# First stage of a two-layer block: f16-half products, rotation on VectorE, unrolled steps

## The edit

Only the first stage is rewritten.

- Rows and weights are each split into an f16 high and an f16 low part, and each product is made of three f16 products (high by high, weights high by rows low, weights low by rows high), so 24 matmuls of 128x512 and 24 of 128x256 a step.
- GpSimd has no work here. VectorE multiplies by the gain, makes the products with cosine and sine over the whole row, and takes both the difference and the sum. ScalarE scales the rows by their inverse norm.
- After the transposes ScalarE writes the high part of all rows and VectorE the low part.
- x has three buffers. Steps alternate between the two images, so that one load of the cosine and sine table serves two steps. Waits on tables, weights, gain and identity are apart from each other, stores of queries and keys are issued as soon as they are made, and results are handed on in three parts.
- The loop is unrolled.

```diff
+    XB = 3
+    XS, WS = 4.0, 8.0
+    assert XS * WS == Q_SCALE == V_SCALE
+    N_STRIPS = 16 * across * fold
+
+    def tile_of(t):
+
+        return t % batches * (seq // TOK) + t // batches
 
...
-        w_sb = m.sb("w", [P, 2, 3 * C])
+        w_in = m.sb("w_in", [P, 2, 3 * C])
+        w_sb = m.sb("w", [P, 2, 2, 3 * C], F16)
         nw = m.sb("nw", [P, C])
         ident = m.sb("id", [P, P])
-        x_sb = m.sb("x", [P, 2, SUB, C])
+        x_sb = m.sb("x", [P, XB, SUB, C])
         rope_sb = m.sb("rope", [P, 2, 2, SUB, P])
         junk = m.sb("junk", [P, SUB, C])
...
+        ss = m.sb("ss", [P, SUB])
+        ms = m.sb("ms", [P, SUB])
+        sd = m.sb("sd", [P, SUB])
+        rs = m.sb("rs", [P, SUB])
+        xs = m.sb("xs", [P, SUB, C])
         xn = m.sb("xn", [P, SUB, C])
-        t_v = m.sb("t_v", [P, 2, SUB, P])
-        t_p = m.sb("t_p", [P, 2, SUB, P])
+        by_cos = m.sb("by_cos", [P, SUB, C])
+        by_sin = m.sb("by_sin", [P, SUB, C])
         h_sb = m.sb("h", [P, 2, SUB, C])
-        ht = m.sb("ht", [P, 2, 2, TOK])
+        ht = m.sb("ht", [P, 2, 2, 2, TOK], F16)
...
+            def load(t):
+                if t >= XB:
+                    sp.wait_ge(scaled, t - XB + 1)
+                sp.dma_start(x_sb[:, t % XB], rows(x, tile_of(t) * TOK)).then_inc(x_in[t % XB], 16)
...
+            def load_rope(k):
+                if k >= 2:
+                    sp.wait_ge(rotated, batches * (k - 1))
                 for a in range(2):
-                    sp.dma_start(rope_sb[:, par, a], rows(rope[a], pos)).then_inc(x_in[par], 16)
...
+            def store(t):
+                par, first = t % 2, tile_of(t) * TOK
+                sp.wait_ge(qk_lo, 3 * (t + 1))
+                for a in range(2):
+                    sp.dma_start(qk_t[a].rearrange("(m p) t -> p m t", p=P)[:, :, first:first + TOK], qk_o[:, par, a]
+                                 ).then_inc(qk_stored[par], 16)
...
+            load(0)
+            sp.dma_start(nw[:], spread(norm_w)).then_inc(nw_in, 16)
+            load_rope(0)
+            sp.dma_start(ident[:], identity).then_inc(id_in, 16)
+            sp.dma_start(w_in[:], w_qkv.rearrange("(k p) n -> p k n", p=P)).then_inc(w_loaded, 16)
+            load(1)
+            load(2)
+            load_rope(1)
+            for t in range(steps):
+                if t + XB < steps:
+                    load(t + XB)
+                if t % batches == 0 and t >= batches and t // batches + 1 < seq // TOK:
+                    load_rope(t // batches + 1)
+                if t == steps - 3:
+                    consts.load(sp)
+                store(t)
...
+            TERMS = [(a, b, c) for a, b in ((0, 0), (0, 1), (1, 0)) for c in range(2)]
+
...
+            def queries_keys(t):
+                pe.wait_ge(ht_made, t + 1)
+                for i in range(4):
+                    if t >= 1 and i < 3:
+                        pe.wait_ge(qk_lo, 3 * (t - 1) + i + 1)
+                    for n, (a, b, c) in enumerate(TERMS):
+                        mm = nc.tensor.matmul(qk_ps[:, i], w_sb[:, a, c, i * P:(i + 1) * P], ht[:, t % 2, b, c],
+                                              start=(n == 0), stop=(n == 5))
+                    if i != 2:
+                        mm.then_inc(qk_made, 1)
+
+            def values(t):
+                if t >= 1:
+                    pe.wait_ge(v_lo, t)
+                for k in range(SUB):
+                    for n, (a, b, c) in enumerate(TERMS):
+                        mm = nc.tensor.matmul(v_ps[:, k], ht[:, t % 2, b, c, k * P:(k + 1) * P], w_sb[:, a, c, 2 * C:3 * C],
+                                              start=(n == 0), stop=(n == 5))
+                mm.then_inc(v_made, 1)
+
...
+            pe.wait_ge(w_made, 1)
+            for t in range(steps):
+                if t + 1 < steps:
+                    transposes(t + 1)
+                queries_keys(t)
+                values(t)
...
+            def scale_rows(t):
+                act.wait_ge(inverted, t + 1)
+                if t >= 1:
+                    act.wait_ge(gained, t)
+                for k in range(SUB):
+                    op = nc.scalar.activation(xs[:, k], x_sb[:, t % XB, k], ACT.Copy, scale=rs[:, k:k + 1])
+                op.then_inc(scaled, 1)
+
+            def copy_rows(t):
+                act.wait_ge(turned, t + 1)
+                if t >= 2:
+                    act.wait_ge(v_made, t - 1)
+                nc.scalar.activation(ht[:, t % 2, 0], t_ps[:], ACT.Copy, scale=XS).then_inc(ht_hi, 1)
+
...
+            for t in range(-3, steps):
+                if 0 <= t + 1 < steps:
+                    copy_rows(t + 1)
+                if 0 <= t + 2 < steps:
+                    scale_rows(t + 2)
+                if t >= 0:
+                    queries_high(t)
+                if t + 3 < steps:
+                    squares(t + 3)
+                if t >= 0:
+                    values_high(t)
+                if t + 3 < steps:
+                    root(t + 3)
+                if t == -2:
+                    act.wait_ge(w_loaded, 16)
+                    nc.scalar.activation(w_sb[:, 0], w_in[:], ACT.Copy, scale=WS).then_inc(w_hi, 1)
...
+            def rotate(t):
+                tile = t // batches
+                dve.wait_ge(scaled, t + 1)
+                nc.vector.tensor_tensor(xn[:], xs[:], over_rows(nw), ALU.mult).then_inc(gained, 1)
+                dve.wait_ge(gained, t + 1)
+                if t % batches == 0:
+                    dve.wait_ge(rope_in[tile % 2], 32 * (tile // 2 + 1))
+                pairs = xn[:].rearrange("p k (c a) -> p k c a", a=2)
+                for out, a in ((by_cos, 0), (by_sin, 1)):
+                    turn = rope_sb[:, tile % 2, a].rearrange("p k (c o) -> p k c o", o=1).to_broadcast([P, SUB, P, 2])
+                    op = nc.vector.tensor_tensor(out[:].rearrange("p k (c a) -> p k c a", a=2), pairs, turn, ALU.mult)
+                op.then_inc(rotated, 1)
+                dve.wait_ge(rotated, t + 1)
+                if t >= 2:
+                    dve.wait_ge(turned, t - 1)
+                nc.vector.tensor_tensor(h_sb[:, t % 2, :, 0::2], by_cos[:, :, 0::2], by_sin[:, :, 1::2], ALU.subtract)
+                nc.vector.tensor_tensor(h_sb[:, t % 2, :, 1::2], by_cos[:, :, 1::2], by_sin[:, :, 0::2], ALU.add
+                                        ).then_inc(h_made, 1)
+
+            def rows_low(t):
+                dve.wait_ge(ht_hi, t + 1)
+                nc.vector.scalar_tensor_tensor(out=ht[:, t % 2, 1], in0=t_ps[:], scalar=XS, in1=ht[:, t % 2, 0],
+                                               op0=ALU.mult, op1=ALU.subtract).then_inc(ht_made, 1)
+
...
+            for t in range(-3, steps):
+                if 0 <= t + 1 < steps:
+                    rows_low(t + 1)
+                if 0 <= t + 2 < steps:
+                    rotate(t + 2)
+                if t >= 0:
+                    queries_low(t)
+                if t + 3 < steps:
+                    mean(t + 3)
+                if t >= 0:
+                    values_low(t)
+                if t + 3 < steps:
+                    invert(t + 3)
+                if t == -2:
+                    dve.wait_ge(w_hi, 1)
+                    nc.vector.scalar_tensor_tensor(out=w_sb[:, 1], in0=w_in[:], scalar=WS, in1=w_sb[:, 0], op0=ALU.mult,
+                                                   op1=ALU.subtract).then_inc(w_made, 1)
...
-        @block.gpsimd
-        def _(pool):
-            for s in (pool_step, odd_done):
-                pool.sem_inc(s, PRIME)
-
-            def step(t, par):
-                pool.wait_ge(normed, made(t))
-                ev, od = xn[:, :, 0::2], xn[:, :, 1::2]
-                nc.gpsimd.tensor_tensor(t_p[:, 0], ev, rope_sb[:, par, 1], ALU.mult)
-                nc.gpsimd.tensor_tensor(t_p[:, 1], od, rope_sb[:, par, 0], ALU.mult).then_inc(pool_step, 1)
-                pool.wait_ge(pool_step, made(t))
-                pool.wait_ge(turned, made_before(t, 2))
-                nc.gpsimd.tensor_tensor(h_sb[:, par, :, 1::2], t_p[:, 0], t_p[:, 1], ALU.add).then_inc(odd_done, 1)
-
...
```

More of the change, by code:

```diff
@@ L137, in qkv_phase @@
     steps = n_tok // TOK
+    batches = n_tok // seq
     across = TOK // (WIN_Y * WIN_X)
-    ROW_UP = Q_SCALE
     fold = P // cols
-    N_STORE = 16 * (2 + across * fold)
-    assert Q_SCALE == V_SCALE
+    XB = 3
[4 more added lines that the diff above has]
+        return t % batches * (seq // TOK) + t // batches
     def by_patch(tile):
@@ L173, in qkv_phase @@
         v_ps = m.psum("v_ps", [P, SUB, C])
[L175 to L193, removed]
+        id_in, nw_in, w_loaded = m.sem("id_in"), m.sem("nw_in"), m.sem("w_loaded")
+        x_in = [m.sem(f"x_in{p}") for p in range(XB)]
+        rope_in = [m.sem(f"rope_in{p}") for p in range(2)]
+        qk_stored = [m.sem(f"qk_stored{p}") for p in range(2)]
+        v_stored = [m.sem(f"v_stored{p}") for p in range(2)]
+        w_hi, w_made = m.sem("w_hi"), m.sem("w_made")
```

(170 more changed lines are left out.)

## The program it belongs to

```python
h = rope2d(rmsnorm(x, norm1_w))      # rmsnorm over 256 channels, then pairs (a, b) turned:
                                     # a*c - b*s, a*s + b*c; c, s by row (first half) or column
qkv = h @ w_qkv                      # (8192, 256) @ (256, 768)
qv, kv, vv = jnp.split(qkv, 3, axis=-1)
```

## Baseline

| what | value |
|---|---|
| median of 3 runs | 4911.6 us |
| profiled execution | 4914.82 us, span 4912.9 us |
| PE busy in the whole span | 4598.8 us (94%) |
| DVE busy | 3864.4 us (79%) |
| ACT busy | 3970.4 us (81%) |
| POOL busy | 661.9 us (13%) |
| first transposes of the first stage start at | 19.48 us |
| last VectorE operation of the first stage starts at, and takes | 228.13 us, 1.23 us |
| first TensorE operation of the window stage starts at | 251.92 us |
| issues of the cosine and sine table in 50 to 200 us | 24 of 256.0 KB |

### One profiled run, no edit

One profiled execution on the slowest core, in us unless ns is written; L12 is line 12 of the kernel. 1 busy time (PEld: TensorE's weight loads), 2 busy tenths in 40 slices (PEclk: granted clock), 3 DMA queues, 4 the chain that ended last, 5 costly groups with the idle time before them and its releaser, 6 DMA issues. The chain is left out here.

```text
span 4912.9 us, 111359 instructions
## 1 busy us (share of the span) xinstructions
PE 4598.8 (94%) x42376; PEld 3086.3 (63%) x42376; DVE 3864.4 (79%) x7469; ACT 3970.4 (81%) x5063; POOL 661.9 (13%) x740
## 2 busy tenths in 40 slices
PE   7789797869999999999999999999999999978996
PEld 4467565536666666666666666666666666656674
DVE  7689654848888888888888888888888888867676
ACT  3377543649999999999999999999999999964542
POOL 3255432520000000000000000000000000002120
PEclk9999898979999999999999999999999999989998
DMA  6787433789999999999999999999999999961112
GB/s 185 206 193 178 109 103 124 237 273 335 359 363 342 360 356 347 345 352 357 351 355 358 340 347 360 348 361 359 357 340 352 359 339 341 338 216 43 43 34 69
DMA packets 521306, 1367.50 MB, mean 278 GB/s; under 512 B 54080, under 2 KB 238528, under 8 KB 515968
## 3 DMA queue, kind: packets, MB, share of 16 engines
q1 hardware_dynamic: 494016, 1320.13, 76.9%
q0 software_dynamic: 18112, 32.56, 2.6%
q10 hardware_dynamic: 8704, 8.39, 0.9%
HBM read 707.53 MB, written 653.33 MB: 277 GB/s over the span
## 5 line engine op out<-in xcount | busy, mean ns | idle before, releaser
L2247 DVE TENSOR_TENSOR f_lo<-f_t_ps,f_hi 128x512 f16<-128x512 f32 x2048 | 1319.6, 686 | 362.2 <-ACT f_hi L2291 308.8
L2297 ACT ACTIVATE f_s<-f_s,f_neg_max 128x1024 f32<-128x1024 f32 x1024 | 1171.8, 1144 | 3.1 <-DVE f_neg_max L2240 2.9
L2189 PE MATMUL f_t_ps<-f_id,f_s 128*128 128x128 f32 x8192 | 1121.9, 280 | 9.4 <-DVE f_lo L2247 9.4
L2285 ACT ACTIVATE f_g<-f_g_ps 128x1024 f32<-128x1024 f32 x1024 | 1051.4, 1027 | 90.9 <-PE f_g_ps L2144 49.9
L2189 PEld LDWEIGHTS f_t_ps<-f_id,f_s 128*128 128x128 f32 x8192 | 871.8, 140 | 377.4 <-issue 296.1
L2291 ACT ACTIVATE f_hi<-f_t_ps 128x1024 f16<-128x1024 f32 x1024 | 1050.6, 1026 | 13.2 <-PE f_t_ps L2189 12.4
L2233 DVE CUSTOM_DVE_ANT_0 f_s<-f_s_ps,f_s,f_run_max 128x1024 f32<-128x1024 f32 x768 | 979.9, 1276 | 32.1 <-issue 18.7
L2201 PE MATMUL f_o_ps<-f_v,f_hi 128*128 128x129 f16 x8192 | 651.2, 221 | 0.4 <-ACT f_hi L2291 0.4
L2137 PE MATMUL f_g_ps<-first_p,first_qv 128*128 128x512 f16 (+1 forms) x2240 | 617.8, 365 | 28.6 <-DMA first_p<-p_tab 20.4
L2171 PE MATMUL f_s_ps<-f_k,f_qc 128*128 128x512 f16 x2048 | 611.8, 380 | 26.5 <-DVE f_run_max L2233 25.7
L2201 PEld LDWEIGHTS f_o_ps<-f_v,f_hi 128*128 128x128 f16 x8192 | 563.8, 98 | 12.1 <-ACT f_hi L2291 0.5
(11 more groups left out here) (230 smaller groups left out, 5819.7 us busy)
## 6 DMA issues: line engine op xcount, KB each, us to landing
f_s<-g_tab SPq DMA_DIRECT2D x1024, 512.0 KB, 6.1
g_tab<-f_g SPq DMA_DIRECT2D x768, 512.0 KB, 4.8
g_tab<-f_g SPq DMA_DIRECT2D x256, 576.0 KB, 4.4
qk_t<-qkv_qk_o SPq DMA_DIRECT2D x32, 512.0 KB
q_tab<-tab_qo SPq DMA_DIRECT2D x16, 1024.0 KB, 5.2
win_q<-qk_t POOLq DMA_DIRECT2D x60, 256.0 KB, 8.3
win_v<-v_strips SPq DMA_DIRECT2D x64, 224.0 KB
v_strips<-qkv_v_o SPq DMA_DIRECT2D x128, 88.0 KB
```

The lines of the kernel that those rows point to most:

```text
L2189: tr = nc.tensor.transpose(t_ps[:, k, :], s_sb[:, n % RING, k * P:(k + 1) * P], id_sb[:])
L2247: nc.vector.tensor_tensor(lo_sb[:, n % 2, ks], t_ps[:, ks], hi_sb[:, n % 2, ks], ALU.subtract).then_inc(lo_half, 1)
L2285: nc.scalar.activation(g_sb[:, c * CH:(c + 1) * CH], g_ps[:], ACT.Copy).then_inc(g_copied, 1)
L2297: nc.scalar.activation(s_sb[:, n % RING], s_sb[:, n % RING], ACT.Exp, bias=neg_max[:, t % 2:t % 2 + 1], scale=sc).then_inc(exped, 1)
```

## A guess before measuring

The prediction took VectorE to bound the first stage at about 11.1 us a step; 22 us from sixteen steps, 3 from the last two and 2 from the start made 27 us less, 4885 us, between 4870 and 4901.

## Timing with the edit

The kernel needs nearly the same time, 0.3% more.

The changed kernel takes 4927.26 us (median of 6 runs, 4925.6 to 4937.31), the kernel before 4911.44 us beside it. The ratio is 1.003, with a 95% interval from 1.0018 to 1.0043. The profiled execution has a span of 4924.0 us, 11.1 us more than before, and the first matmul of the window stage starts at 263.01 us in place of 251.92 us, 11.1 us later. So the whole difference of the two spans arises in the first stage.

A forecast was written before the change was run, and what follows sets the result against it.

The forecast's parts named there:

- the transfers stay below: First stage: transfers, 0.80 of the time before and with half the table traffic gone, stay below VectorE's step time.
- step of 11.1 us: First stage: VectorE sets the pace, 10.4 us of operations and about 0.7 of handoffs a step, against about 12.5 before.
- TensorE no longer sets the pace: First stage: TensorE's work a step falls from 11.8 us to an estimated 9.0, at most 11.0, so VectorE sets the pace.
- VectorE's operations are cheap without GpSimd: First stage: a 128x512 elementwise operation takes 0.69 us, as the 1.78 beside GpSimd includes waiting for it, which disappears.
- The way to 5020 us: First stage: operations cost 1.78 us without GpSimd too, a step 19.5 us; slower by over 0.2% had chance 0.04.
- 22 us in the steady steps: First stage: 1.4 us saved in each of sixteen steps, 22 us in all.
- The start 2 us and the last two steps 3 us shorter: First stage: the start no longer waits for weights, some 2 us; the last two steps, without rotation, give some 3.

## Review

### Why the prediction was wrong

The prediction was 4885 us (4870 to 4901), 27 us faster. The kernel came out 16 us slower, at 4927.26 us against 4911.44. The step that failed is that the transfers stay below: the step of 11.1 us had 0.7 us for handoffs between the engines and nothing for a load that comes late.

The main cause: each load of x and of the cosine and sine table is issued by SyncE behind the stores of the step before, which wait for that step's last result, and this now leaves the load no time before its first use. SyncE issues every load and store of the stage in one order, and the squares now run three steps ahead of the products where they ran two. VectorE wants the table at 113.42 us and SyncE issues it at 114.42; it is used at 119.94. With both loads issued one step earlier and nothing else changed, the waits for them are gone in the steady steps, a step falls from 15.0 to 10.34 us, and the kernel takes 4877.19 us (0.9914 of the kernel before, which took 4918.83 us beside it). That gain of 41.6 us is more than the 27 forecast, so the parts of the forecast that held were too small together.

- **That TensorE no longer sets the pace: right.** Its work in a step went from 11.8 us to 5.34 + 2.79 + 1.04 = 9.2 us (9.0 forecast). A float32 product cost 0.89 us and an f16 one 0.22. The Trainium skill, FP8 and Floating Point Precision, section TensorE Precision Notes, has true float32 as four passes through the array; this trace agrees.
- **That VectorE's operations are cheap without GpSimd: right.** Operations of 128x512 in float32 took 0.69 us where one had taken 1.78, and 128x1024 took 1.23. In the kernel before, GpSimd's own product ran from 110.74 to 112.53 us; VectorE's operation that started just ahead of it, at 110.69, took 0.69 us, and the one that started beside it, at 111.30, took 1.78 and ended 0.55 us after it. The Trainium skill, GPSIMD Engine Reference, section Architecture, says that GpSimd's SBUF ports are shared with VectorE; these durations fit that, though no run took away GpSimd's work alone. The way to 5020 us that the prediction named, through a price of 1.78 us without GpSimd too, did not come true.
- **A VectorE-bound step of 11.1 us: right in mechanism, 0.8 us too long.** With the loads early it is 10.34 us, of which VectorE is busy 9.7 (96.95 us in ten steps, 10.4 forecast).
- **That the transfers stay below: this step failed.** It was judged by share (0.80 of the time before, less traffic after), and the share did stay below, at 0.61. But a share says nothing of when a load may start. The diff showed both lines: the squares run three steps ahead with a load for step t+3 at the head of step t, and the table is loaded at the head of the step that turns by it. The table alone costs 38.6 us of VectorE's waits, six times up to 6.9 us. With the table alone issued a step earlier the kernel takes 4894.6 us, with x alone 4921.27.
- **22 us in the steady steps: turned into a loss.** Steps were to go from 12.5 to 11.1 us and went to 15.0.
- **The start 2 us and the last two steps 3 us shorter: right, and too small.** The first transposes start at 14.75 us, against 19.48. The last two steps, without a rotation, take 7.8 us each (VectorE's last value parts start at 226.32, 234.11 and 241.91 us), where they took about 11.8 (204.50, 216.38 and 228.13).

The Trainium skill, DMA: Bandwidth & Descriptors, section Anatomy of one DMA — SWDGE (gpsimd) path, says that DMA engines do not wait on semaphores and that any wait happens on the issuing sequencer. That section is on the path of GpSimd's transfers; SyncE's rows agree for its own: in the changed kernel the x and table loads come 0.04 and 0.49 us after the eight store issues that had waited for results. In the kernel before, with its loads moved behind the stores and nothing else changed, a step took 25.0 us in place of 12.5 and the kernel 5078.64 us (1.0326 of the kernel before), so this order costs time with the old compute too, and more of it.

Spans of the first stage, by the start of the first window matmul: 251.92 us before, 263.01 changed, 259.72 with x alone early, 229.33 with the table alone early, 207.40 with both. The rest of the kernel took 4661.0, 4661.0, 4658.8, 4664.6 and 4668.1 us in the same order. Why this rest differs, and so why only 48.5 of the 55.6 us reach the span, stays open.

### What to carry to other kernels

For each load, write down the step in which it is issued, what stands ahead of it on its issuing engine and what that waits for, and the step of its first use; here the deeper pipeline took a step of lead from x, and the added buffer gave nothing until the issue moved too. A transfer share below 1 (0.61 here) is no evidence that loads are hidden. When a rewrite makes the bounding engine faster, test the new order of loads by itself before the rewrite is judged: here it was worth 55.6 us on a first stage of 263, and 48.5 of the whole span.

### What the runs showed that was not expected

- Two late loads hide each other. With x alone issued a step earlier the first stage ended 3.3 us sooner and the waits for the table grew from 38.6 to 51.0 us; with the table alone early it ended 33.7 us sooner, with both 55.6.
- A wait of ScalarE for x of about 4 us a step costs VectorE 1.6 us: a step took 12.0 us with the table alone early and 10.34 with both.
- TensorE's clock follows the waits without setting the time. In the changed kernel, after an idle of 10.50 us, the eight transposes took 1.97 us in place of 1.04 at a granted clock of 1.2 GHz, and the mean granted clock over ten steps was 0.82 of 2.4 GHz; with the loads early it was 1.00. No wait of VectorE in the ten steps of the changed kernel ends on TensorE directly.
- The same eight store issues take SyncE 3.57 us in one step and 4.96 us in another of the changed kernel, and the load of x behind them is issued 0.04 us after they end, so their issue time delays a load too.
